# Layer-norm work of the natural-row pass handed to VectorE in pieces of 128 rows

**Profiler page.** The page is one execution under the profiler, slowest core; times in us unless marked ns, Lnnn a source line. Parts: engine busy times, 40 slices in busy tenths (PEclk is TensorE's granted clock), DMA queues, the critical chain, the costliest instruction groups (busy, mean ns, idle before and its releaser), DMA issues.

```text
span 1269.1 us, 16306 instructions
## 1 busy us (share of the span) xinstructions
PE 1233.1 (97%) x6080; PEld 1021.1 (80%) x6080; DVE 977.3 (77%) x1262; ACT 890.3 (70%) x1474; POOL 119.2 (9%) x164
## 2 busy tenths in 40 slices
PE   6999999999999999999999999999998999999998
PEld 5888888888888887787787787888887888888886
DVE  7998777787777888997888989574646956449887
ACT  5777777777777888777787787565536745348774
POOL 1010000000000223202112211010101000000000
PEclk9999999999999999999999999999998999999999
DMA  9877778878878977999999998785656868658794
GB/s 290 304 290 287 266 269 292 298 267 299 299 266 314 340 290 277 307 341 319 305 316 310 328 345 324 256 300 198 239 194 229 305 229 297 256 212 326 267 391 170
DMA packets 116655, 362.17 MB, mean 285 GB/s; under 512 B 5728, under 2 KB 12640, under 8 KB 116576
## 3 DMA queue, kind: packets, MB, share of 16 engines
q1 hardware_dynamic: 112352, 359.03, 78.9%
q10 hardware_dynamic: 4224, 2.10, 0.6%
HBM read 291.90 MB, written 69.21 MB: 285 GB/s over the span
## 4 chain that ended last, share of the span: by engine, by line
PE 45%; DVE 8%; ACT 3%; issue 2%; POOL 2%; POOLq 0%; ACTq 0%; DVEq 0%
PE psP L1116 12%; PE psT L1116 8%; PE psQ L1116 6%; PE psP L1118 6%; PE psT L1118 4%; PE psQ L1118 3%; DVE lo L1002 3%; PE psE L1127 1%; DVE lo L1031 1%; ACT acc L544 1%; ACT hi L665 1%; DVE x L790 1%; DVE hj_lo L1002 1%; DVE stats L754 1%; ACT hi L695 1%
## 5 line engine op out<-in xcount | busy, mean ns | idle before, releaser
L1031 DVE TENSOR_TENSOR lo<-raw,hi 128x1024 fp32r<-128x1024 f32 x231 | 276.7, 1221 | 117.4 <-ACT hi L695 116.7
L695 ACT ACTIVATE hi<-raw 128x1024 fp32r<-128x1024 f32 x231 | 240.5, 1057 | 127.9 <-PE psT L1118 75.5
L1116 PE MATMUL psP<-hi,h_hi 128*128 128x512 f32 x614 | 205.3, 415 | 6.9 <-DVE lo L1002 3.6
L878 DVE TENSOR_TENSOR lo<-stage,hi 128x1024 fp32r<-128x1024 f32 x128 | 156.2, 1220 | 70.2 <-ACT hi L592 69.3
L1116 PE MATMUL psP<-lo,h_hi 128*128 128x512 f32 x614 | 190.8, 392 | 0.0
L1118 PE MATMUL psP<-hi,h_lo 128*128 128x512 f32 x614 | 189.5, 390 | 0.0
L818 DVE TENSOR_TENSOR lo<-raw,hi 128x1024 fp32r<-128x1024 f32 x128 | 155.7, 1216 | 5.2 <-ACT hi L558 5.2
L584 ACT ACTIVATE stage<-psT 128x512 f32<-128x512 f32 x256 | 148.8, 587 | 8.9 <-PE psT L1162 8.1
L1162 PE MATMUL psT<-ident,raw 128*128 128x128 f32 x1024 | 134.2, 274 | 12.5 <-DMA raw<-in_adj_dram 12.4
L592 ACT ACTIVATE hi<-stage 128x1024 fp32r<-128x1024 f32 x72 | 76.2, 1058 | 97.5 <-PE psQ L1092 97.3
L1162 PEld LDWEIGHTS psT<-ident,raw 128*128 128x128 f32 x1024 | 119.5, 141 | 29.0 <-issue 13.0
(11 more groups left out here) (194 smaller groups left out, 1855.0 us busy)
## 6 DMA issues: line engine op xcount, KB each, us to landing
raw<-adjT_scratch SPq DMA_DIRECT2D x144, 1024.0 KB, 5.1
raw<-in_adj_dram SPq DMA_DIRECT2D x124, 1024.0 KB, 7.5
adjT_scratch<-stage SPq DMA_DIRECT2D x64, 1024.0 KB, 5.2
keep<-in_adj_dram SPq DMA_DIRECT2D x4, 1024.0 KB, 11.4
keep<-adjT_scratch SPq DMA_DIRECT2D x3, 1024.0 KB, 4.9
out_dram<-x ACTq DMA_DIRECT2D x8, 256.0 KB, 4.5
acc<-adjT_scratch SPq DMA_DIRECT2D x1, 1024.0 KB, 7.2
x<-in_x_dram SPq DMA_DIRECT2D x2, 256.0 KB, 3.2
```

Source lines behind the costliest of these rows:

```text
L695: act.activation(hi_at(place2(n)), tile2(n), ACT.Copy).then_inc(a_hi, 1)
L878: dve.tensor_tensor(lo_t, t_dst(q), f32(hi_t), ALU.subtract).then_inc(t_lo, 1)
L1031: dve.tensor_tensor(lo_at(place2(n)), tile2(n), f32(hi_at(place2(n))), ALU.subtract).then_inc(a_lo, 1)
L1116: pe.matmul(dst[:, b, :], wh, m[:, half[b]], start=opens, stop=False)
```

**Old kernel.**

| what | value |
|---|---|
| median of 3 runs | 1273.06 us (1271.01 to 1273.23) |
| profiled execution | 1270.93 us, its span 1269.1 us |
| PE, DVE, ACT busy | 97%, 77%, 70% of the span |
| `lo` of this pass (L1002) | 501.1 to 698.1 us for nearly all of it |
| one tile on PE with no wait, start to start | 1.36 us (540.56 and 541.92 us in the chain of waits) |
| PE waiting for `lo` or `hj_lo` of L1002 | 7.5 us in all |
| PE's weight loads waiting for the same | 14.6 us in all, most of it the same gaps |

**Computes.**

```python
h = relu(layernorm(x)); x = x + (adj / rowsum(adj)) @ h @ W_in + (adj.T / rowsum(adj.T)) @ h @ W_out
h = relu(layernorm(x)); x = x + (adj.T @ h) / adj.sum(axis=0)[:, None]
h = relu(layernorm(x)); x = x + concat([h, adj @ h], axis=1) @ weight
h = relu(layernorm(x)); x1 = swish(adj @ h @ W + b); x = x + swish(adj @ x1 @ W + b)
```

**Change tried.** The scaled additions, the statistics and the aggregates take a tile number for each of their four 128-row pieces in place of one for all four; a semaphore is raised after the fourth piece only. The tables move with it.

```diff
-        AFTER0 = dict(rows=(4, 5), add=(7, 10), stats=(9, 12), aggregate=(11, 14), norm=(15, 18), split=(17, 20))
-        AFTER1 = dict(rows=(4, 5), add=(7, 9), stats=(11, 13), aggregate=(14, 16), norm=(18, 20), turn=(21, 23),
-                      turn_out=(23, 25), w_top=(25, 27), w_top_out=(28, 30))
-        LAST1 = dict(AFTER1, stats=(10, 13), aggregate=(12, 15), norm=(16, 19), split=(18, 21))
+        AFTER0 = dict(rows=(8, 10), update=((2, 3, 4, 5), (5, 6, 7, 8)), add=((9, 10, 10, 11), (12, 13, 13, 14)),
+                      stats=((12, 13, 13, 14), (15, 16, 16, 17)), aggregate=((15, 15, 15, 15), (18, 18, 18, 18)),
+                      norm=(18, 21), split=(20, 23))
+        AFTER1 = dict(rows=(4, 5), add=((7, 8, 9, 10), (11, 12, 13, 14)), stats=((11, 12, 13, 14), (15, 16, 17, 18)),
+                      aggregate=((16, 16, 17, 17), (19, 19, 20, 20)), norm=(20, 22), turn=(23, 25),
+                      turn_out=(25, 27), w_top=(27, 28), w_top_out=(29, 30))
+        LAST1 = dict(AFTER1, add=((7, 7, 8, 8), (9, 9, 10, 10)), stats=((9, 9, 10, 10), (11, 11, 12, 12)),
+                     aggregate=((12, 12, 12, 12), (14, 14, 14, 14)), norm=(16, 18), split=(18, 20))
...
-            def ln_a(i, rows):
-                for t in range(GT):
+            def ln_a(i, rows, pieces=range(GT)):
+                for t in pieces:
                     ins = dve.bn_stats(stats[:, i, t, :], rows(t))
-                ins.then_inc(ln_stats, 1)
...
+                    if t == GT - 1:
+                        ins.then_inc(ln_stats, 1)
...
+            def pieces(tiles, k):
+                return [t for t in range(GT) if tiles[t] == k]
...
-                    if k == plan["add"][i]:
-                        if i == 0:
-                            dve.wait_ge(pool_late, 1)
-                        scaled_add(E0 + 2 * (c - 1) + i, i, col, lambda t: cols(c1, (c - 1) * TS + i * GT + t, 1))
-                    if k == plan["stats"][i]:
-                        ln_a(i, x_rows(col))
-                    if k == plan["aggregate"][i]:
-                        ln_b(i)
+                    if k == plan["add"][i][0] and i == 0:
+                        dve.wait_ge(pool_late, 1)
+                    scaled_add(E0 + 2 * (c - 1) + i, i, col, lambda t: cols(c1, (c - 1) * TS + i * GT + t, 1),
+                               pieces(plan["add"][i], k))
+                    ln_a(i, x_rows(col), pieces(plan["stats"][i], k))
+                    ln_b(i, pieces(plan["aggregate"][i], k))
```

More of the change, by code:

```diff
@@ L751, in _, with ln_b @@
         def _(dve):
-            def ln_a(i, rows):
-                for t in range(GT):
+            def ln_a(i, rows, pieces=range(GT)):
+                for t in pieces:
                     ins = dve.bn_stats(stats[:, i, t, :], rows(t))
-                ins.then_inc(ln_stats, 1)
-            def ln_b(i):
-                for t in range(GT):
+                    if t == GT - 1:
+                        ins.then_inc(ln_stats, 1)
+            def ln_b(i, pieces=range(GT)):
+                for t in pieces:
                     ins = dve.bn_aggr(meanvar[:, i, t, :], stats[:, i, t, :])
-                ins.then_inc(ln_mv, 1)
+                    if t == GT - 1:
+                        ins.then_inc(ln_mv, 1)
+            def pieces(tiles, k):
+                return [t for t in range(GT) if tiles[t] == k]
             def ln_d(i, index, rows, dst):
@@ L783, in x_rows, with scaled_add @@
                     else x[:, first_col + t * P:first_col + (t + 1) * P]
-            def scaled_add(e, bank, first_col, inv):
-                dve.wait_ge(e_done, e + 1)
+            def scaled_add(e, bank, first_col, inv, pieces=range(GT)):
+                if 0 in pieces:
+                    dve.wait_ge(e_done, e + 1)
                 xr = x_rows(first_col)
-                for t in range(GT):
+                for t in pieces:
                     ins = dve.scalar_tensor_tensor(xr(t), psE[:, bank, t * P:(t + 1) * P], inv(t), xr(t),
                                                    op0=ALU.mult, op1=ALU.add)
-                ins.then_inc(e_used, 1)
+                    if t == GT - 1:
+                        ins.then_inc(e_used, 1)
             def first_rows(g):
@@ L903, in row_factors, with row_update @@
                 dve.reciprocal(rs_inv[:, r], rs_den[:, r]).then_inc(rs_inv_ok, 1)
-            def row_update(G):
-                dve.wait_ge(rs_inv_ok, G + 1)
+            def row_update(G, pieces=range(GT)):
+                if 0 in pieces:
+                    dve.wait_ge(rs_inv_ok, G + 1)
                 scaled_add(2 * (SL - 1) + G, G % 2, G * BANK,
-                           lambda t: rs_inv[:, G * GT + t:G * GT + t + 1])
+                           lambda t: rs_inv[:, G * GT + t:G * GT + t + 1], pieces)
             def ln_group(G, step):
@@ L941, in last_of_pass0 @@
                 for i in range(2):
-                    if k == 4 + 2 * i:
-                        row_update(NG - 2 + i)
+                    row_update(NG - 2 + i, pieces(AFTER0["update"][i], k))
                     col = N - WIDE + i * BANK
-                    if k == AFTER0["add"][i]:
+                    if k == AFTER0["add"][i][0]:
                         if i == 0:
                             dve.wait_ge(cs_inv_ok, SL)
-                            dve.wait_ge(e_used, 2 * (SL - 1) + NG)
-                        scaled_add(2 * SL + NG - 2 + i, i, col, lambda t: cs_inv[:, i * GT + t:i * GT + t + 1])
-                    if k == AFTER0["stats"][i]:
-                        ln_a(i, x_rows(col))
-                    if k == AFTER0["aggregate"][i]:
-                        ln_b(i)
+                        dve.wait_ge(e_used, 2 * (SL - 1) + NG - 1 + i)
+                    scaled_add(2 * SL + NG - 2 + i, i, col, lambda t: cs_inv[:, i * GT + t:i * GT + t + 1],
+                               pieces(AFTER0["add"][i], k))
+                    ln_a(i, x_rows(col), pieces(AFTER0["stats"][i], k))
+                    ln_b(i, pieces(AFTER0["aggregate"][i], k))
                 if k == 22:
@@ L966, in last_chunk @@
                     col = (c - 1) * WIDE + i * BANK
-                    if k == plan["add"][i]:
-                        if i == 0:
-                            dve.wait_ge(pool_late, 1)
-                        scaled_add(E0 + 2 * (c - 1) + i, i, col, lambda t: cols(c1, (c - 1) * TS + i * GT + t, 1))
-                    if k == plan["stats"][i]:
-                        ln_a(i, x_rows(col))
-                    if k == plan["aggregate"][i]:
-                        ln_b(i)
+                    if k == plan["add"][i][0] and i == 0:
[4 more added lines that the diff above has]
+                    ln_b(i, pieces(plan["aggregate"][i], k))
             def norm_waits(e, ln, k, plan):
                 for i in range(2):
-                    if k == plan["stats"][i]:
+                    if k == plan["stats"][i][0]:
                         dve.wait_ge(e_used, e + i + 1)
-                    if k == plan["aggregate"][i]:
+                    if k == plan["aggregate"][i][0]:
                         dve.wait_ge(ln_stats, ln + i + 1)
@@ L1217, in last_of_pass0 @@
                 for i in range(2):
-                    if k == 4 + i:
+                    if k == AFTER0["rows"][i]:
                         pe.wait_ge(p_out, 2 * SL - 1 + i)
```

**After the run.** Run time stayed within half a per cent, up by 0.43%.

The changed kernel took 1279.11 us (median of 5 runs, 1277.69 to 1279.57), the kernel before 1271.86 us beside it (5 runs, 1271.01 to 1273.23). The estimated ratio of the two is 1.0043 with a 95% interval from 1.0027 to 1.0058; the medians themselves lie 7.25 us apart, a ratio of 1.0057. It is slower, the outcome to which the prediction gave a chance of 0.53, and by about twice the 3.2 us that it added up. The span of the profiled execution grew from 1269.1 to 1277.3 us.

A forecast was written before the change was run, and what follows sets the result against it. PE was taken to bound the pass. Terms of 1.8 + 0.7 + 1.3 = 3.8 us, taken as 3.2 us slower, gave a forecast of 1276.3 us, with a range of 1269.5 to 1281.5 us.

The forecast's parts named there:

- chunk ends: Copies two tiles behind `w_top`, not three: ACT stands 1.36 us more, a third reaching PE at three ends, 1.3 us.
- DVE's bursts cost PE nothing: Where DVE is full with additions and statistics PE loses nothing, so breaking up the bursts removes no PE wait by itself.
- normalisations in three middle chunks: ACT waits longer for GpSimd's factors; PE's gaps at both groups grow, 0.6 us a chunk, 1.8 us for three.
- the first chunk and the last stretch: The first chunk loses a tile of aggregate-to-normalisation distance, the last bunches both normalisations: 0.7 us together.
- The rival: At normalisations, even spread readies factors when ACT asks: about 1 us less in five stretches, 1268 us; faster had chance 0.20.

**Why the prediction was right in direction and short in size.**

**The main cause.** In the first four chunks the change put the end of each group's aggregate three or four tiles later and its normalisation only two or three tiles later; in the last stretch it put the two normalisations two tiles apart in place of three. ACT, which must make a `hi` for every tile that TensorE (PE) takes, stands for the factors that GpSimd computes from the aggregate: 16.2 us in five stretches before, 20.5 us after (3.83 to 5.38 us in the first chunk, 2.50 to 3.45 us in the second). Measured between recurring points of the two traces, the change lost 8.6 us in this pass, and 5.7 us of it lie around the normalisations. Without two events of single executions (a GpSimd operation 1.15 us late in the kernel before, two falls of the granted clock worth 1.2 us in the changed one) ACT's wait grew by 5.5 us and PE lost 5.6 us there. In the second and third chunk the two agree one by one (0.95 and 0.94 us, 0.96 and 0.96 us); in the others only their sum does (1.55 and 2.3 us in the first chunk, 1.75 and 0.5 us in the fourth). With the additions, statistics and aggregates whole and back at their old tiles, and everything behind them left at the new ones, the wait fell to 8.7 us and the kernel took 1268.78 us against 1270.43 us for the kernel before, where the change stood 7.25 us above it. That edit made the distance from aggregate to normalisation longer than it was before the change, and it also put the products that make the rows of the first chunk back at their old tiles, which was not tried alone.

**The second cause, forecast too small.** The copies behind the `w_top` products stand two tiles behind them in place of three. ACT is then late for the last tile of the chunk: PE's weight load waits 0.8 us and its matmul 0.41 us at each of four chunk ends. With the copies one tile later again the stretch between the same two waits was 50.43 us in place of 51.15 us, so 0.72 us, and 2.9 us if each of the four costs the same. The kernel before with only those products moved that close to their copies took 1274.69 us against 1271.01 us.

**DVE's bursts cost PE nothing, as predicted.** PE was busy all of the 12 us in which DVE was full, before and after. The new places with every step whole again took 1280.03 us against 1271.01 us: the pieces are not the loss, and that they gain anything is not shown. A piece of an addition and one of statistics between two `lo` made the `lo` start 1.59 us apart in place of 1.13 us, 0.46 us for the two; whole, they took (1.04 + 0.79) / 4 = 0.46 us for the same share. No room on DVE is won or lost by spreading them.

**The terms of the sum.**

| term | predicted, us | measured, us | without the two events, us |
|---|---|---|---|
| normalisations in three middle chunks | 1.8 | 2.2 (0.94 - 0.19 + 1.41) | 2.4 |
| the first chunk and the last stretch | 0.7 | 3.5 (2.58 + 0.95) | 3.2 |
| chunk ends | 1.3 (three) | 2.9 (four) | 2.9 |
| sum | 3.8, taken as 3.2 | 8.6 in the traces, 7.25 in the medians | 8.5 |

The steps that failed are the sizes of the second term and of the third. The last stretch is the first tiles of the next pass. I worked out the second chunk in detail (aggregate near 573.7 us, wait of ACT 3.0 us; counted from the chunk's start the aggregate came where I put it; the wait was 3.45 us, 0.4 us of that because GpSimd took 4.1 us and not 3.7) and then gave the first chunk and the last stretch a round 0.7 us together. In the first chunk the aggregate moves four tiles and the normalisation three, ACT's wait grew by 1.55 us, and PE's longest wait there went from 0.81 to 2.30 us. For the chunk ends I took 1.36 us more standing of ACT, let a third of it reach PE, and overlooked the fourth chunk end, in the first tiles of the next pass. Against the run with the copies one tile later ACT stood 0.95 us more at each chunk end (7.5 against 3.7 us in four), and 0.72 us of it reached PE. Against the kernel before, ACT stood only 0.4 us more (7.5 against 5.9 us in four): its total standing does not measure this loss.

**The rival did not come about.** I gave "an even spread keeps DVE so close behind ACT that the factors are ready" as the way to a faster kernel. ACT's wait grew in four of the five stretches. It seems to fall in the third chunk, from 3.64 to 3.45 us, but the first number holds the late GpSimd operation of that one execution; the kernel before with only its products moved waited 2.49 us there. The factors were only nearly ready where the aggregate came early, not where it came evenly.

**A misstep on the way.** I then expected that the first normalisation one tile later would win 3 to 5 us. Its own wait did fall from 3.45 to 2.15 us, but the second came right behind it, waited 1.35 us itself, and the kernel took 1282.24 us against 1271.01 us, 11.2 us above the kernel before, where the change is 7.25 us above it. Two times without a `hi` should not follow each other closely: PE takes a tile in 1.36 us, and ACT needs 1.0 us to make one, so between them ACT wins back, by this estimate, only some 0.4 us a tile.

**What to carry to other kernels.**

Where an in-order engine waits for a result that crosses three engines, look for the distance between the step that ends the chain's first link and the step that needs its last, in tiles of the bottleneck; breaking the steps up or moving all of them later left the work the same here and won nothing, since that distance did not grow. Move the producer earlier rather than the consumer later, since the consumer has others behind it (here a second normalisation, and copies at the end of the chunk). Work out the first and the last stretch with the same care as the middle ones: they had other tables and held 3.5 of the 8.6 us (3.2 without the fall of the clock).

**What the runs showed of the hardware.**

**GpSimd behind DVE.** The same GpSimd operation on 4 elements a partition (`var_eps`) shows 0.23 us where DVE runs no `lo` when it starts, and 1.08 to 1.31 us where DVE runs one, whose length is 1.2 us. In the eight traces of this case it took longer three times, 2.25, 3.99 and 8.53 us, each time under a row of DVE operations. GpSimd's spans in a profile are rough, but what follows them moves along: ACT waited 3.95 us behind the longest. In the changed kernel, DVE rows (first) and GpSimd's (second) of one stretch:

```profile
576.53 1.21 DVE L1010 TENSOR_TENSOR lo<-raw,hi 128x1024 fp32r<-128x1024 f32 x1
```

```profile
576.53 1.30 POOL L480 TENSOR_SCALAR var_eps<-meanvar 128x4 f32<-128x4 f32 x1 [30.60 <-DVE meanvar L764]
...
580.72 0.23 POOL L480 TENSOR_SCALAR var_eps<-meanvar 128x4 f32<-128x4 f32 x1 [0.19 <-DVE meanvar L764]
```

At 580.72 us DVE had nothing to do, as ACT was normalising. The Trainium skill, "SBUF — State Buffer", section "Who interferes with whom", says that a DVE instruction with two SBUF inputs contends with a GpSimd instruction that reads SBUF, as its second input comes through the shared read interface. It calls the sharing an exclusive lock; of DVE's two-port modes it says that whoever issues first keeps the pair for the whole instruction and the other is fully blocked. A `lo` has two inputs in SBUF, and the durations above agree with such a lock; the 8.53 us goes further, since the waiting operation got no turn between eight DVE operations. No run here took the sharing away, so the cause of these durations is read from the overlap, not shown by an experiment. By these durations the chain to the factors is longest where DVE is fullest: from the start of `var_eps` to the end of the fourth operation 4.0 us behind 576.53 us, and 1.9 us behind 580.72 us.

**TensorE's clock.** In the profiled execution of the change the granted clock fell after the two longest waits of PE, 2.30 and 2.29 us, to the lower of its two levels (1.2 of 2.4 GHz). Windows with PE's busy time, clock, DMA share and GB/s:

```profile
533.00:536.00 3.00, 2.63 (x6) 0.51 0.50 120
536.00:540.00 4.00, 4.00 (x18) 0.94 1.03 374
690.00:694.00 4.00, 4.00 (x13) 0.57 0.83 272
```

With the copies one tile later the same wait, 2.32 us at the same place, left the clock at 1.00:

```profile
533.00:536.00 3.00, 2.63 (x11) 1.00 0.50 108
```

and a wait of 3.04 us in another run did too. In this pass and the first tiles of the next the eight traces have 13 waits of PE over 2 us, of 2.07 to 3.97 us: behind seven of them the granted clock is under 1.00, behind six, of 2.29 to 3.04 us, it is not. So the length of the wait alone does not decide it, and what does stays open.

The first fall cost little, as the wait of 0.41 us that otherwise follows is not there: the next common wait came at 584.47 us with the fall and at 584.17 us without it, 0.3 us. The second cost more: from the wait at 688.58 us to the one at 726.36 us it is 37.78 us, with the copies later 36.16 us (686.84 to 723.00 us). Of these 1.62 us 0.72 are the chunk end, and 0.9 us are left for the clock. Together that is 1.2 us of the 8.6 us between the two traces. It is not the main cause of the slower median: the mean granted clock of the profiled execution was 0.993, and the other four of the changed kernel, at 0.995 to 0.997, took 1277.69 to 1279.57 us.
